# Attention masks put on the probabilities by GpSimd, and a buffer for each local block of keys

**Profile.** One profiled execution on the slowest core, in us unless ns is written; L12 is line 12 of the kernel. 1 busy time (PEld: TensorE's weight loads), 2 busy tenths in 40 slices (PEclk: granted clock), 3 DMA queues, 4 the chain that ended last, 5 costly groups with the idle time before them and its releaser, 6 DMA issues. The chain is left out here.

```text
span 618.1 us, 15865 instructions
## 1 busy us (share of the span) xinstructions
PE 501.2 (81%) x6076; PEld 299.9 (49%) x6076; DVE 403.4 (65%) x979; ACT 317.5 (51%) x509; POOL 192.3 (31%) x278
## 2 busy tenths in 40 slices
PE   1877196999999999999999998778987728989820
PEld 1543142354453544545444452446664518888820
DVE  6793095777858678695976930169999525555517
ACT  0675001666758486685757768545555104545510
POOL 7532195000010100001010063034656505556633
PEclk9898555899999999999999999968999759999975
DMA  7168911523042331303224000191000232222218
GB/s 178 52 176 268 270 35 39 104 52 85 11 90 57 73 73 36 90 21 75 72 61 85 1 7 1 42 344 42 22 32 22 71 67 66 76 76 84 73 53 240
DMA packets 63530, 51.36 MB, mean 83 GB/s; under 512 B 24656, under 2 KB 48208, under 8 KB 63456
## 3 DMA queue, kind: packets, MB, share of 16 engines
q1 hardware_dynamic: 57168, 43.26, 26.6%
q0 software_dynamic: 2592, 5.33, 2.8%
q10 hardware_dynamic: 3696, 1.77, 1.1%
HBM read 31.82 MB, written 18.12 MB: 81 GB/s over the span
## 5 line engine op out<-in xcount | busy, mean ns | idle before, releaser
L866 ACT ACTIVATE work<-psum 128x1024 f32<-128x1024 f32 (+2 forms) x224 | 187.3, 872 | 134.5 <-PE psum L987 71.2
L900 DVE TENSOR_REDUCE work<-psum 128x1 f32<-128x512 f32 (+3 forms) x320 | 179.9, 630 | 20.3 <-PE psum L1073 19.1
L1065 PE MATMUL psum<-work 56*128 56x512 bf16 (+3 forms) x384 | 101.1, 352 | 18.1 <-DVE psum L885 17.9
L1023 PE MATMUL psum<-work 128*9 128x512 f32 (+3 forms) x768 | 80.6, 493 | 0.3 <-ACT work L880 0.3
L789 POOL TENSOR_TENSOR work<-work 128x32 bf16<-128x32 f32 x16 | 4.0, 252 | 239.5 <-DVE work L906 199.7
L1065 PEld LDWEIGHTS psum<-work 56*128 56x128 bf16 x384 | 30.3, 96 | 90.4 <-DVE work L900 63.8
L977 PE MATMUL psum<-work 59*128 59x512 bf16 (+3 forms) x384 | 70.3, 332 | 2.8 <-ACT work L866 2.1
L1662 POOL DMA_INDIRECT expert_d<-work x48 | 49.7, 1035 | 47.9 <-ACT work L1690 33.4
L1743 PE MATMUL psum<-work 128*128 128x128 f32 x384 | 52.0, 280 | 0.0
L937 DVE RECIPROCAL work<-psum 128x16 f32<-128x16 f32 x32 | 8.2, 255 | 63.8 <-PE psum L1048 63.8
L1743 PEld LDWEIGHTS psum<-work 128*128 128x128 f32 x384 | 47.9, 196 | 0.0
(11 more groups left out here) (197 smaller groups left out, 927.4 us busy)
## 6 DMA issues: line engine op xcount, KB each, us to landing
work<-q_parts_d SPq DMA_DIRECT2D x64, 64.0 KB
work<-gate_up_dram SPq DMA_DIRECT2D x1, 4096.0 KB, 14.3
work<-sorted_d SPq DMA_DIRECT2D x48, 64.5 KB, 1.8
q_parts_d<-work SPq DMA_DIRECT2D x12, 256.0 KB, 3.3
k_parts_d<-work SPq DMA_DIRECT2D x12, 256.0 KB, 3.7
work<-q_parts_d SPq DMA_DIRECT2D x32, 96.0 KB
work<-k_parts_d SPq DMA_DIRECT2D x32, 96.0 KB
v_d<-work SPq DMA_DIRECT2D x4, 576.0 KB, 4.7
```

Source lines behind the costliest of these rows:

```text
L866: act.activation(dst, src, ACT.Exp).then_inc(s_exp, 1)
L900: dve.tensor_reduce(maxes[G][:, SIDE[h], first:first + by * (count - 1) + 1:by], bank[:, 0:count * cols].rearrange("p (c k) -> p c k", c=c ...
L1023: mm = pe.matmul(psum[32 * h:32 * h + VW, OUT, q0 - half * HALF:HALF], v_u[u][:, kb, h, :], probs[(s * STEPS + c) % NPROBS][:, SIDE[h], 0: ...
L1065: mm = pe.matmul(bank[:, to:to + cols], q_rep[u][products(f), p, qt * P:(qt + 1) * P], k_rep[u][products(f), p, k0:k0 + cols], start=to == ...
```

**Timings so far.**

| what | value |
|---|---|
| median of 3 executions | 618.02 us (615.37 to 621.94) |
| the profiled execution | 619.83 us, span 618.1 us |
| busy over the span: TensorE, VectorE, ScalarE, GpSimd | 501.2, 403.4, 317.5, 192.3 us |
| attention stage, from the timeline and the windows | about 130 to 400 us |
| busy from 230 to 280 us: TensorE, VectorE, ScalarE, GpSimd | 49.96, 40.83, 34.26, 2.48 us, granted clock 1.00 |
| 140 to 380 us: TensorE's load for the maxima's matmul waits for VectorE | 49.3 us in 86 waits |
| 140 to 380 us: ScalarE's exponential waits for a local score | 45.8 us in 44 waits |

**Reference program.**

```python
q = proj(Wq) * scale                       # B, S, E = 4, 1024, 128; 16 heads of 8
k, v = proj(Wk), proj(Wv)
i = jnp.arange(S)[:, None]
j = jnp.arange(S)[None, :]
causal = j <= i                            # heads 0 to 7
local = causal & (j >= i - WINDOW)         # heads 8 to 15, WINDOW = 32
...
scores = jnp.einsum('bhsd,bhtd->bhst', qh, kh)
scores = jnp.where(mask, scores, NEG_INF)
w = jax.nn.softmax(scores, axis=-1)
out = jnp.einsum('bhst,bhtd->bhsd', w, vh)
...
x = x + ga * (attn @ Wo.T + bo)            # then layernorm, router, 16 experts and a shared FFN
```

**Patch.** Masks for the exponentials are no longer added to the scores: the exponential is taken of the bare score, and GpSimd then sets the probabilities outside the mask to zero, with one `affine_select` for a chunk on the diagonal of a global head and two for each local block. The weighing waits for GpSimd instead of ScalarE there. The masks of the maxima stay as they are. Local probabilities have eight buffers of their own; a unit's local weighings all come behind its last local score, and each global weighing comes behind the score group two further on. The durations in `plan` are changed with it.

```diff
+++ after.py
@@ -62,9 +62,8 @@
 
 
         masks = dict(halves=sb("halves", [P, 2, P], BF16), both=sb("both", [P, 2, ROWS], BF16),
-                     qk=sb("mask_qk", [P, 2, ROWS], BF16), kq=sb("mask_kq", [P, 2, ROWS], BF16),
-                     lq=sb("mask_lq", [P, 2 * WINDOW], BF16), first=sb("mask_first", [P, WINDOW], BF16),
-                     lk=sb("mask_lk", [P, 2, BAND], BF16))
+                     qk=sb("mask_qk", [P, 2, ROWS], BF16),
+                     lq=sb("mask_lq", [P, 2 * WINDOW], BF16), first=sb("mask_first", [P, WINDOW], BF16))
         masks = {name: tile[:] for name, tile in masks.items()}
...
 
@@ -534,24 +528,28 @@
     return steps + [("turn_m", s, G)] + [("max_l", s, h) for h in (0, 1, 2, 3)] + [("turn_m", s, L)]
 
 
+def score_steps(s):
+    groups = [[("score_g", s, c, pair) for pair in range(2)] if chunk(c)[3] > 256 else [("score_g", s, c, None)]
+              for c in range(len(CHUNKS))]
+    return groups + [[("score_l", s, kt)] for kt in range(TPB)]
+
+
 def weighing(s):
 
-    scores, weighs = [], []
+
+    steps = []
     for c in range(len(CHUNKS)):
-        w = chunk(c)[3]
-        scores.append([("score_g", s, c, pair) for pair in range(2)] if w > 256 else [("score_g", s, c, None)])
-        weighs.append([("weigh_g", s, c)])
+        steps.append((s * STEPS + c + 2, [("weigh_g", s, c)]))
         if c in (3, len(CHUNKS) - 1):
-            weighs[-1].append(("out", s, G, CHUNKS[c][0]))
+            steps[-1][1].append(("out", s, G, CHUNKS[c][0]))
     for kt in range(TPB):
-        scores.append([("score_l", s, kt)])
-
-        weighs.append([("weigh_l", s, kt, 0 if kt < 4 else 1)])
+
+        steps.append(((s + 1) * STEPS - 1, [("weigh_l", s, kt, 0 if kt < 4 else 1)]))
         if kt in (3, TPB - 1):
-            weighs[-1].append(("out", s, L, kt // 4))
+            steps[-1][1].append(("out", s, L, kt // 4))
         if kt == 3:
-            weighs[-1].append(("weigh_l", s, kt, 1))
-    return scores, weighs
+            steps[-1][1].append(("weigh_l", s, kt, 1))
+    return steps
 
 def plan():
@@ -559,24 +557,18 @@
 
 
     main = []
-    scores, weighs = [], []
-    for s in range(UNITS):
-        a, w = weighing(s)
-        scores, weighs = scores + a, weighs + w
-    behind = 0
-    for n, group in enumerate(scores):
+    weighs = [x for s in range(UNITS) for x in weighing(s)]
+    for n, group in enumerate(x for s in range(UNITS) for x in score_steps(s)):
         main += group
-        ahead = 2 if n >= 2 and len(group) == 1 else 1
-        while behind <= n - ahead:
-            main += weighs[behind]
-            behind += 1
-    for group in weighs[behind:]:
+        while weighs and weighs[0][0] <= n:
+            main += weighs.pop(0)[1]
+    for _, group in weighs:
         main += group
     ring = [step for s in range(UNITS) for step in maxima(s)]
     turns = []
     order = []
-    pe = act = dve = 0.0
-    groups, rings, buffers = [0.0, 0.0], [0.0] * RING, [0.0] * NPROBS
+    pe = act = dve = pool = 0.0
+    groups, rings, buffers, bands = [0.0, 0.0], [0.0] * RING, [0.0] * NPROBS, [0.0] * TPB
     rows_in, turned, loaded = {}, {}, {(s, q): 0.0 for s in (0, 1) for q in (G, L)}
...
     exps, summed = {}, {}
@@ -622,22 +614,28 @@
         if kind in ("score_g", "score_l"):
             if kind == "score_g":
                 _, _, c, pair = step
-                _, _, _, w, diagonal = chunk(c)
-                cost = (w / 2.4 + 40 + 100 * diagonal) * (1 if pair is not None else 2)
+                w, diagonal = chunk(c)[3:5]
+                cost = (w / 2.4 + 40) * (1 if pair is not None else 2)
                 cols, k = (2 if pair is not None else 4) * w, c
-                first = pair in (None, 0)
+                free = buffers[c % NPROBS] if pair in (None, 0) else 0
+                selections = 1 if diagonal and pair in (None, 1) else 0
             else:
-                cost, cols, k, first = 400, 4 * BAND, len(CHUNKS) + step[2], True
+                cost, cols, k, free, selections = 250, 4 * BAND, len(CHUNKS) + step[2], bands[step[2]], 2
             pe = start + cost
-            act = max(act, pe + 250, buffers[k % NPROBS] if first else 0) + 200 + cols / 1.2
+            act = max(act, pe + 250, free) + 200 + cols / 1.2
             groups[n % 2] = act + 100
             exps[s, k] = act
+            if selections:
+                pool = max(pool, act + 100) + 700 * selections
+                exps[s, k] = pool
             n += 1
         elif kind in ("weigh_g", "weigh_l"):
-            k = step[2] + (len(CHUNKS) if kind == "weigh_l" else 0)
-            w = chunk(k)[3] if kind == "weigh_g" else WINDOW if step[2:] == (3, 1) else BAND
-            pe = start + w * 4 / 2.4 + 100
-            buffers[k % NPROBS] = pe + 250
+            w = chunk(step[2])[3] if kind == "weigh_g" else WINDOW if step[2:] == (3, 1) else BAND
+            pe = start + w * 4 / 2.4 + 110
+            if kind == "weigh_g":
+                buffers[step[2] % NPROBS] = pe + 250
+            else:
+                bands[step[2]] = pe + 250
             if step[2] == (len(CHUNKS) if kind == "weigh_g" else TPB) - 1:
                 loaded[s + NU, G if kind == "weigh_g" else L] = pe + 14000
         elif kind == "out":
@@ -659,7 +657,7 @@
                 dve += 250
                 summed[s, G] = dve
         else:
-            ring_step(step, start, 1100, 690)
+            ring_step(step, start, 700, 690)
             if step[2] == LAST_L:
                 summed[s, L] = dve
     return order
@@ -681,7 +679,9 @@
         k_rep.append(k_of(work, u).rearrange("p (h s) -> p h s", h=UH // 2))
         v_u.append(values_of(work, u))
         part(UNIT)
+    assert len(CHUNKS) % NPROBS == 0
     probs = [part(4 * HALF).rearrange("p (h s) -> p h s", h=4) for _ in range(NPROBS)]
+    band_probs = [part(4 * BAND).rearrange("p (h s) -> p h s", h=4) for _ in range(TPB)]
     o_sb = [part(S) for _ in (G, L)]
...
     s_zero = sem("zeros_made")
@@ -715,6 +716,8 @@
     ring_at = {x: n for n, x in enumerate(rings)}
     score_at = {x: n for n, x in enumerate(x for x in order if x[0] in ("score_g", "score_l"))}
 
+    masked_at = {x[:3]: n for n, x in enumerate(x for x in order if x[0] == "score_l" or
+                                                x[0] == "score_g" and x[3] in (None, 1) and chunk(x[2])[4])}
     FIRST = ring_at["turn_m", 0, G] + 1
 
@@ -818,9 +821,29 @@
                 pool.tensor_tensor(size[:, b, :], mod_rows[:, b, 0, :], bo_sb[:, :], ALU.mult).then_inc(s_gates, 1)
             pool.wait_ge(s_gates, 12 + B)
 
-            for kind, s, *which in order:
-                if kind == "turn_m":
-                    split(s, which[0])
+            for step in order:
+                kind, s = step[:2]
+                if kind == "max_g" and step[2:] == LAST_G:
+                    split(s, G)
+                elif kind == "max_l" and step[2] == LAST_L:
+                    split(s, L)
+                elif kind == "score_g" and step[:3] in masked_at and step[3] in (None, 1):
+
+                    diagonals = probs[step[2] % NPROBS][:, :, 0:P]
+                    pool.wait_ge(s_exp, score_at[step] + 1 + 2)
+                    pool.affine_select(out=diagonals, in_=diagonals, compare_op=ALU.is_ge, fill=0.0, base=0,
+                                       pattern=[[0, 4], [1, P]], channel_multiplier=-1).then_inc(s_masked, 1)
+                elif kind == "score_l":
+
+                    kt = step[2]
+                    w = min(BAND, S - kt * P)
+                    later, earlier = band_probs[kt][:, :, 0:P], band_probs[kt][:, :, WINDOW:w]
+                    pool.wait_ge(s_exp, score_at[step] + 1 + 2)
+                    pool.affine_select(out=later, in_=later, compare_op=ALU.is_ge, fill=0.0, base=0,
+                                       pattern=[[0, 4], [1, P]], channel_multiplier=-1).then_inc(s_later, 1)
+                    pool.wait_ge(s_later, s * TPB + kt + 1)
+                    pool.affine_select(out=earlier, in_=earlier, compare_op=ALU.is_ge, fill=0.0, base=0,
+                                       pattern=[[0, 4], [-1, w - WINDOW]], channel_multiplier=1).then_inc(s_masked, 1)
 
                 xb = x_sb[:, b * TPB:(b + 1) * TPB, :]
@@ -843,20 +866,24 @@
                 kind, s = step[:2]
                 if kind in ("score_g", "score_l"):
                     n = score_at[step]
-                    quad, kt = (G, step[2]) if kind == "score_g" else (L, step[2])
-                    k = kt if quad == G else len(CHUNKS) + kt
-                    to = probs[(s * STEPS + k) % NPROBS]
                     bank = 2 * (n % 2)
                     act.wait_ge(s_score, n + 1)
-                    if s * STEPS + k >= NPROBS and (kind == "score_l" or step[3] in (None, 0)):
-
-                        act.wait_ge(s_weigh, weighed(s, k - NPROBS) if k >= NPROBS else
-                                    weighed(s - 1, STEPS + k - NPROBS))
```

(64 more changed lines are left out.)

**Estimate beforehand.** TensorE was taken to set the attention stage's pace. After the change, 18 us of global exponentials plus a 13.5 us local stretch made 31.5 us a unit, saving 2 us each, 16 in all: 602 us, between 587 and 620.

**After the run.** The kernel now needs 6.6% more time.

The changed kernel takes 658.9 us (median of 4 executions, 657.7 to 661.01) against 618.07 us before (median of 4, one more than in the table above): a ratio of 1.0659, 95% interval 1.0594 to 1.0724, so 41 us slower.

The account below looks back on a forecast made before the run.

Parts of the forecast that it names:

- That time taken off TensorE is time off the kernel: Attention stage: TensorE sets the pace, busy 49.96 of 50 us; removing mask matmuls brings at most 28 us, to 590 us.
- That 3.5 us of TensorE go in each unit: Mask matmuls removed per attention unit: 2.2 us from eight local scores plus 1.3 us from sixteen diagonal pairs.
- The unit of 33.6 us: Attention stage before the change: eight units of about 33.6 us each follow one another.
- The saving of 2 us a unit: Part of the 3.5 us taken off TensorE that was expected to remain per attention unit, 16 us in all.
- a sum of 31.5: Attention unit after the change: 18 us of global exponentials plus a local stretch of 13.5 us.
- The price of a selection: GpSimd selection of 512 elements a partition: continued from smaller ones to 0.65 to 1.0 us, taken as 0.75.
- The prediction's way to a slower kernel: Selection of 1.0 us: local stretch 16.5 us, unit 34.5, kernel about 625 us; slower in general had chance 0.15.
- The local stretch of 13.5 us: Part of each unit where 16 local selections come in one bunch on GpSimd and ScalarE stands idle: 13.5 us.
- the global one of 18: Part of each unit with twenty global exponentials of about 0.9 us on ScalarE: 18 us.
- the 12.5 foreseen: GpSimd's 16 local selections in one bunch need about 12.5 us; their scores and exponentials need under 7 us.
- in total hidden: GpSimd's 24 added selections per unit, 18 us, were in total to be hidden.

**Why the prediction was wrong.**

The prediction gave 602 us, 16 us faster; the kernel became 41 us slower. The main cause is the masks on GpSimd: with the new order, the new buffers and all masks left on TensorE the kernel took 632.6 us (ratio 1.017), and moving the masks from there to GpSimd brought it to 1.0659. Between these two kernels a unit of attention grew from 38.1 to 40.7 us, and the end of the stage by 11.2 us. The gain that was to pay for it did not exist: the kernel before, with its mask matmuls simply left out, ran at 0.9992 (0.9956 to 1.0028) of its time.

- **That time taken off TensorE is time off the kernel, since it is busy for 49.96 us in 50: wrong, and the first step to fail.** With the mask matmuls left out the time stayed, and TensorE's idle time rose by 7.8 us in 200. Of these, 7.2 us are five waits of 1.0 to 1.7 us in the rows of small matmuls for local maxima, for nothing that the profile shows. The share at half clock rose from 4% to 14%, which costs at most 1.9 us a unit (an estimate: half of the 20 us more at half clock, over 5.4 units). With the 1.4 us of idle time a unit that makes 3.3 us, enough to use up what was removed. So the run shows that the gain did not come, and not that another engine sets the pace: ScalarE still waits for TensorE's scores there, 66.6 us in the 200 (63.6 before). Why these waits come stays open, and so does how much VectorE would have held back without them: the weight loads for the maxima waited 52.7 us for it in these 200 us, against 43.4 before. The Trainium skill, Perfetto Trace Analysis, section "Tensor Engine Instruction (MATMUL, LD_WEIGHTS)", says that TensorE's profile time "is a model, not a measurement", since the ends are estimated. No run here tells how much of the busy share of 99.5% was such an estimate.
- **That 3.5 us of TensorE go in each unit: somewhat too large.** In the run without the mask matmuls, a local score took 0.22 us less of TensorE on average, by the starts of its matmuls at full clock, and not 0.27. With the diagonal pairs it is about 2.8 us a unit. The 0.42 us that the prediction read for a masked local score stopped ahead of two of its four products. This miss is small beside the one above.
- **The unit of 33.6 us in the kernel before: misread.** It fits a stage of 130 to 400 us divided by eight, but the first unit's first output copy stands at 116.7 us already. By the first output copies a unit took 36.7 us. The saving of 2 us a unit was the difference of that 33.6 and a sum of 31.5; against 36.7 the same sum would have promised 5.
- **The price of a selection: taken at 0.75 us, measured 0.635.** The prediction's way to a slower kernel hung on 1.0 us for it. The kernel became slower with selections cheaper than assumed, so that this way was not the one.
- **The local stretch of 13.5 us and the global one of 18: both too short.** GpSimd took 11.8 us from its first local selection (251.13 us) to its last (262.92), close to the 12.5 foreseen. But the split of the next unit's maxima waits in the same queue, and the next unit's work on TensorE waits for the split (1.72 us idle); then come weighing, output copy (0.81 us idle), weighing and copy again, in series. From the first local score (249.80) to the next unit's first score (267.28) it took 17.5 us. The rest of the unit took 23.3 us, and ScalarE, whose 18 us were to set it, was busy for 18.7 of them while TensorE, with maxima beside the scores, was busy for 22.9. With the local selections alone left out, the kernel took 638.6 us instead of 658.9.
- **The clock was taken as full and was not in the sum.** After some 2 us with almost no matmul (0.28 busy us from 256 to 258) it fell to 1.2 GHz for 10 us, in seven units alike. With eight useless matmuls in that gap the kernel took 650.7 us, and a unit whose clock stayed full took 38.25 us instead of 40.9, about the 38.1 of the kernel with all masks on TensorE. That suggests that the gap and the slow clock behind it are nearly all that the selections cost inside a unit; the filling was not tried on other kernels. The Trainium skill, TensorE: Matmul & The Clock Gate, section "HAM oscillation — how this bites in real kernels", describes a loop whose matmul groups each start at the slow clock because of the wait ahead of them; the trace agrees, one fall in each unit.
- **GpSimd's selections "in total hidden": missed at the end of the stage.** 13.6 us of other work of GpSimd had run under the last unit and came to stand behind the last selection, which moved the start of the next stage 11.0 us further behind the last unit. Put between earlier units, that work made the kernel 7.8 us quicker (651.1 us).
- **The new order by itself was put at nothing: wrong.** The local weighings in one bunch, with the order and the buffers that go with it, cost 10 us with no selection at all. Interleaving the local weighings again, with every selection kept, gave back 8 us (650.9 us).

The parts overlap: the filling, the moved work and the interleaving were each measured alone, and their gains are not to be added.

**What to carry to other kernels.**

A TensorE that is busy for 99% of a stage does not promise that time taken off it comes back. Leave the work out once before moving it elsewhere: that run shows what the move can gain in the same order, and here it was nothing. When work moves to an engine that has slack in total, lay out its queue in the stretch where the work comes in a bunch, and list what else waits in that queue: here the split of the maxima and the preparations of the next stage. A gap of 2 us on TensorE has to be priced with the slow clock behind it, here 2.6 us.

**What the runs showed of the hardware.**

Leaving 18% of TensorE's matmuls in the stage out (3,311 to 2,729 records in 200 us) went with a granted clock of 0.93 on average instead of 0.98, so that less work ran slower. Eight useless matmuls of 512 columns in a gap of 1.7 us kept the clock at 1.00 through whole units, four of seven, and three of those units were shorter by 2.6 us each.

With the mask matmuls left out, TensorE also stood still five times in 200 us, for 1.0 to 1.7 us, within a row of 32 small matmuls (56x32 and 56x64), waiting for nothing that the profile shows. At the one at 213 us the DMA engines were 86% busy in the window ahead. In the kernel before TensorE had no idle time in these rows, only its weight loads waited there, 0.2 us at most. The cause was not tried.
